# One encoder layer with attention and two of eight experts: values without ones, a second set of buffers, another order on GpSimd

**Trace summary.** The page is one execution under the profiler, slowest core; times in us unless marked ns, Lnnn a source line. Parts: engine busy times, 40 slices in busy tenths (PEclk is TensorE's granted clock), DMA queues, the critical chain, the costliest instruction groups (busy, mean ns, idle before and its releaser), DMA issues.

```text
span 1087.3 us, 21367 instructions
## 1 busy us (share of the span) xinstructions
PE 891.4 (82%) x6870; PEld 566.9 (52%) x6870; DVE 715.6 (66%) x1660; ACT 584.1 (54%) x1078; POOL 452.0 (42%) x522
## 2 busy tenths in 40 slices
PE   4777869884777778878786798968998999999996
PEld 2544423231242323323241586757886778888875
DVE  6453688775548778787875285657774666666664
ACT  2544537563748667676767272525453345454553
POOL 2000003323434555647463736345456444545341
PEclk9898988787579887879787799899998999999999
DMA  9887757763575747484724542213232222323221
GB/s 207 276 266 260 256 194 222 230 172 100 171 221 153 211 133 213 128 226 126 220 80 129 204 92 59 46 26 82 44 46 44 43 50 45 56 46 53 39 43 24
DMA packets 149224, 142.35 MB, mean 131 GB/s; under 512 B 41888, under 2 KB 127776, under 8 KB 148992
## 3 DMA queue, kind: packets, MB, share of 16 engines
q1 hardware_dynamic: 117856, 97.92, 31.0%
q0 software_dynamic: 15680, 18.95, 10.8%
q10 hardware_dynamic: 15584, 24.12, 6.8%
HBM read 87.50 MB, written 53.19 MB: 129 GB/s over the span
## 4 chain that ended last, share of the span: by engine, by line
PE 39%; DVE 17%; DMA 14%; issue 11%; SPq 10%; ACT 4%; DVEq 2%; POOL 1%; another core or an unknown queue 1%; ACTq 0%; POOLq 0%
PE banks L730 14%; PE banks L747 12%; SPq L1824 5%; DMA arena<-in_L_ffn_w 4%; DMA qk_parts<-weights 3%; PE banks L664 3%; PE banks L652 2%; PE banks L609 2%; DVE arena L1464 2%; DVE arena L1179 2%; DVE arena L1177 2%; DMA late_weights<-arena 2%; PE banks L594 2%; DVE arena L1462 1%; DVE arena L1027 1%
## 5 line engine op out<-in xcount | busy, mean ns | idle before, releaser
L954 ACT ACTIVATE arena<-banks,arena 128x256 f32<-128x256 f32 (+1 forms) x312 | 152.0, 543 | 218.8 <-issue 121.5
L730 PE MATMUL banks<-arena,weights 128*128 128x256 f16 (+1 forms) x1872 | 211.4, 267 | 18.3 <-issue 17.4
L747 PE MATMUL banks<-weights,arena 128*128 x1704 | 202.0, 278 | 15.6 <-DVE arena L1464 15.6
L1645 POOL DMA_INDIRECT out<-arena x71 | 117.3, 1652 | 211.8 <-DVE arena L1475 127.1
L730 PEld LDWEIGHTS banks<-arena,weights 128*128 x1872 | 173.1, 98 | 51.2 <-issue 24.4
L747 PEld LDWEIGHTS banks<-weights,arena 128*128 128x128 f16 x1704 | 167.5, 100 | 42.1 <-issue 19.4
L609 PE MATMUL banks<-arena 50*128 50x128 f16 (+3 forms) x512 | 126.3, 348 | 42.2 <-ACT arena L880 14.9
L1462 DVE TENSOR_SCALAR arena<-arena 128x512 f16<-128x512 f32 (+1 forms) x156 | 74.2, 476 | 84.5 <-ACT arena L954 70.2
L581 PE MATMUL banks<-arena 48*128 48x128 f16 (+3 forms) x512 | 101.5, 343 | 32.3 <-DVE arena L1177 20.7
L609 PEld LDWEIGHTS banks<-arena 50*128 50x128 f16 x512 | 38.0, 102 | 153.5 <-issue 52.9
L1464 DVE SCALAR_TENSOR_TENSOR arena<-arena 128x512 f16<-128x512 f32 (+1 forms) x156 | 112.2, 719 | 5.5
(11 more groups left out here) (179 smaller groups left out, 1330.5 us busy)
## 6 DMA issues: line engine op xcount, KB each, us to landing
weights<-in_L_ffn_w ACTq DMA_DIRECT2D x16, 1024.0 KB, 8.1
arena<-in_L_ffn_w SPq DMA_DIRECT2D x32, 512.0 KB, 5.1
qk_parts<-weights SPq DMA_DIRECT2D x96, 128.0 KB
arena<-qk_parts SPq DMA_DIRECT2D x128, 96.0 KB, 3.5
v_rows<-weights SPq DMA_DIRECT2D x8, 1024.0 KB, 9.2
weighed_values<-arena SPq DMA_DIRECT2D x32, 256.0 KB
token_rows<-arena SPq DMA_DIRECT2D x12, 512.0 KB, 4.3
weights<-in_L_attn_x ACTq DMA_DIRECT2D x8, 512.0 KB, 8.4
```

The source lines that it names most:

```text
L730: m = pe.matmul(bank[:, c * TILE:c * TILE + WIDTH[j]], w1[:, k, wp, f:f + P], xp[:, k, 0:WIDTH[j]], start=(i == 0), stop=(i == len(terms) ...
L747: m = pe.matmul(bank[:, c * D:(c + 1) * D], hp[:, f, c * P:(c + 1) * P], w2[:, f // (FC // 2), wp, f % (FC // 2), :], start=(f == 0 and i ...
L954: m = act.activation(h_32[r % 2][:, c, 0:WIDTH[j]], banks[:, 1 + c2, c * TILE:c * TILE + WIDTH[j]], ACT.Gelu, bias=b1_now[j % 2][:, 2 * c2 ...
L1645: g.indirect_dma_start(acc_dram[:, :], bass.IndirectOffsetOnAxis(slot_of(j, c), 0), y[j % 2][:, c, :], None, compute_op=ALU.add).then_inc( ...
```

**Timings so far.**

- median of 3 runs: 1087.86 us (1086.61 to 1093.52)
- the profiled execution: 1089.15 us, its span 1087.3 us
- busy share of the span: PE 82%, DVE 66%, ACT 54%, POOL 42%
- mean DMA rate: 131 GB/s
- PE busy, 900 to 1000 us: 100.00 of 100 us

**Task.**

```python
def attention(x):                      # x is layernormed; B=8, S=512, D=256
    q, k, v = split_heads(x @ W_qkv + b_qkv)
    scores = jnp.einsum('bhqd,bhkd->bhqk', q, k) * 16 ** -0.5
    attn = jax.nn.softmax(jnp.where(causal, -jnp.inf, scores), axis=-1)
    return merge_heads(jnp.einsum('bhqk,bhkd->bhqd', attn, v)) @ W_out + b_out

def experts(x):
    xn = layernorm(x) * gamma + beta
    probs = softmax(xn @ gate_w)
    w, idx = jax.lax.top_k(probs, 2)
    w = w / w.sum(-1, keepdims=True)   # cw: w spread over the 8 experts
    h = jax.nn.gelu(jnp.einsum('bld,edh->eblh', xn, w1) + b1, approximate=False)
    out_e = jnp.einsum('eblh,ehd->ebld', h, w2) + b2
    return jnp.einsum('ble,ebld->bld', cw, out_e) + x

x = x + attention(layernorm(x))
x = x + experts(x)
```

**Patch.** Values go to DRAM and come back without the ones, so a row of a batch has 256 values in place of 512, and within each group of four heads the heads alternate. The ones stand in the SBUF tiles for good: GpSimd writes them once, into the second tile at the start and into the first one (which lies in lent room of the weights) after the first maxima of the expert weights are known. The stationary operand of the weighing is a slice with a stride of four. The parts of queries and keys have two sets of buffers, by the batch's parity, each with its own semaphores. On GpSimd's timetable the split of the maxima comes 6 ticks earlier, the reduction over partitions (a stage of its own now) 14 ticks later, VectorE's second half of the scales 12 ticks later, and the add of the bias 18 ticks later. The second scatter of a tile doesn't wait for the first one in the first 21 tiles.

```diff
@@ -125,7 +125,7 @@
         qk_dram = dram("qk_parts", (2, B, H, 3, HD, T), F16)
-        v_dram = dram("v_rows", (B, T, H, 2 * HD), F32)
+        v_dram = dram("v_rows", (B, T, H, HD), F32)
         o_dram = dram("weighed_values", (2, P, T), F32)
@@ -185,9 +185,13 @@
         p_T = [area.take(HG * PT_LEN, h=HG, c=PT_LEN) for area in (lent, a2)]
-        v_one = [area.take(TT * HG * 2 * HD, t=TT, h=HG, d=2 * HD) for area in (lent, a2)]
-        LENT = -(-(HG * PT_LEN + TT * HG * 2 * HD) // HALF)
+        V_WIDE, V_LEN = 2 * HG * HD, TT * 2 * HG * HD
+        v_one = [area.take(V_LEN) for area in (lent, a2)]
+        v_blocks = [x[:, 0:TT * V_WIDE].rearrange("p (t d) -> p t d", t=TT) for x in v_one]
+        LENT = -(-(HG * PT_LEN + V_LEN) // HALF)
         assert LENT == late_dram.shape[0] and LENT * HALF == 3 * EW // 2
@@ -232,8 +236,8 @@
         qk_full = [a1.take(T) for _ in range(2)]
-        qk_part = [a1.take(2 * T // 2, F16, s=2, t=T) for _ in range(2 * KC)]
-        v_out = a1.take(2 * TT * D, t=TT, h=H, d=2 * HD)
+        qk_part = [[a1.take(2 * T // 2, F16, s=2, t=T) for _ in range(2 * KC)] for _ in range(2)]
+        v_out = a1.take(TT * D, t=TT, d=D)
         moments_1 = [a1.take(2 * TT * 6, t=2 * TT, s=6) for _ in range(2)]
@@ -308,7 +312,7 @@
             if u + 1 < UNITS:
-                at(base - 8, "top_split", u + 1)
+                at(base - 14, "top_split", u + 1)
                 at(base + 5, "top_turn", u + 1)
@@ -333,7 +337,8 @@
         at(8 * 36 + 60, "find_scales", 0)
-        at(8 * 36 + 80, "find_scales_2", 0)
+        at(8 * 36 + 74, "all_tops", 0)
+        at(8 * 36 + 92, "find_scales_2", 0)
         split_ticks = [392 + 32 * i for i in range(LENT)]
@@ -349,7 +354,7 @@
             at(base + 142, "load_again", b)
-            at(base + 168, "with_bias", b)
+            at(base + 186, "with_bias", b)
             base += 78 if b == B - 1 else 8
@@ -484,6 +489,14 @@
+        def qk_stored(c, b):
+            return sem(f"qk_store{c}_{b % 2}"), 48 * (b // 2 + 1)
+        def v_and_ones(u, kt, h):
+            return v_blocks[u % 2][:, kt, h:V_WIDE:HG]
         def gathered_in(j):
@@ -642,6 +655,7 @@
                 if kt == W_ORDER[0]:
+                    w.wait_ge(sem("ones_set"), 1)
                     w.wait_ge(sem(f"v_in{u % 2}"), 16 * (u // 2 + 1))
@@ -649,7 +663,7 @@
                     a, width = PT_AT[kt], T - kt * P
-                    m = pe.matmul(banks[32 * h:32 * h + 32, O_BANK, kt * P:T], v_one[u % 2][:, kt, h, :],
+                    m = pe.matmul(banks[32 * h:32 * h + 32, O_BANK, kt * P:T], v_and_ones(u, kt, h),
                                   p_T[u % 2][:, h, a:a + width], start=(kt == W_ORDER[0]), stop=(kt == W_ORDER[-1]),
@@ -826,9 +840,9 @@
                     w.wait_ge(sem("qk_made"), number + 1)
-                    if b > 0:
-                        w.wait_ge(sem(f"qk_store{c}"), 48 * b)
-                    act.activation(qk_part[c][:, 0, :], banks[:, 5 + c % 2, :], ACT.Identity, bias=b_qk[:, c:c + 1],
+                    if b >= 2:
+                        w.wait_ge(*qk_stored(c, b - 2))
+                    act.activation(qk_part[b % 2][c][:, 0, :], banks[:, 5 + c % 2, :], ACT.Identity, bias=b_qk[:, c:c + 1],
                                    scale=scale)
@@ -1003,7 +1017,8 @@
                     for c in range(2 * KC):
-                        w.wait_ge(sem(f"qk_store{c}"), 48 * B)
+                        w.wait_ge(*qk_stored(c, B - 2))
+                        w.wait_ge(*qk_stored(c, B - 1))
                     w.wait_ge(sem("v_store"), 16 * B)
@@ -1108,10 +1123,11 @@
                         w.wait_ge(sem("v_store"), 16 * b)
-                    v.tensor_tensor(v_out[:, 2 * half:2 * half + 2, :, 0:HD],
-                                    banks[:, (4, 7)[half], :].rearrange("p (s h d) -> p s h d", s=2, h=H),
-                                    b_v.rearrange("p (h d) -> p h d", h=H).unsqueeze(1).broadcast_to([P, 2, H, HD]),
-                                    ALU.add).then_inc(sem("v_added"), 1)
+                    v.tensor_tensor(
+                        v_out[:, 2 * half:2 * half + 2, :].rearrange("p s (g d h) -> p s g h d", g=NG, h=HG),
+                        banks[:, (4, 7)[half], :].rearrange("p (s g h d) -> p s g h d", s=2, g=NG, h=HG),
+                        b_v.rearrange("p (g h d) -> p g h d", g=NG, h=HG).unsqueeze(1).broadcast_to(
+                            [P, 2, NG, HG, HD]), ALU.add).then_inc(sem("v_added"), 1)
                 for c in range(2 * KC):
@@ -1120,7 +1136,7 @@
                     w.wait_ge(sem("qk_full"), number + 1)
-                    both(qk_part[c][:, 1, :], qk_full[number % 2], qk_part[c][:, 0, :], ALU.subtract).then_inc(
+                    both(qk_part[b % 2][c][:, 1, :], qk_full[number % 2], qk_part[b % 2][c][:, 0, :], ALU.subtract).then_inc(
                         sem("qk_low"), 1)
@@ -1569,9 +1585,13 @@
             g.partition_all_reduce(Q_ALL, Q_OWN, P, bass.bass_isa.ReduceOp.max).then_inc(sem("qk_all"), 1)
+            g.memset(v_blocks[1][:, :, HG * HD:V_WIDE], 1.0)
             for s in range(4):
-                g.memset(k_st[s], float(2 ** SHIFT))
-            g.memset(v_out[:, :, :, HD:2 * HD], 1.0).then_inc(sem("memory_set"), 1)
+                m = g.memset(k_st[s], float(2 ** SHIFT))
+            m.then_inc(sem("memory_set"), 1)
+            w.wait_ge(sem("tops"), 2 * LATE)
+            g.memset(v_blocks[0][:, :, HG * HD:V_WIDE], 1.0).then_inc(sem("ones_set"), 1)
@@ -1640,7 +1660,8 @@
                 for c in range(CHUNKS[j]):
-                    if j + c > 0:
+                    if j > 0 and (c == 0 or PART_OF[j] >= ALL):
                         w.wait_ge(sem("added"), 16 * (CHUNKS_TO[j] + c))
@@ -1656,7 +1677,7 @@
                     place(*n)
-                elif stage == "find_scales":
+                elif stage == "all_tops":
                     w.wait_ge(sem("own_tops"), 1)
@@ -1712,8 +1733,8 @@
                 w.wait_ge(sem("memory_set"), 1)
-                w.wait_ge(sem(f"qk_store{g // 2}"), 48 * (b + 1))
-                w.wait_ge(sem(f"qk_store{KC + g // 2}"), 48 * (b + 1))
+                w.wait_ge(*qk_stored(g // 2, b))
+                w.wait_ge(*qk_stored(KC + g // 2, b))
                 for j in range(PAIR):
@@ -1727,9 +1748,9 @@
                 w.wait_ge(sem("tops"), 2 * LATE)
-                sp.dma_start(v_one[u % 2].rearrange("p t h d -> p t (h d)"),
+                sp.dma_start(v_blocks[u % 2][:, :, 0:HG * HD],
                              v_dram[b].rearrange("(t p) h d -> p t (h d)", p=P)[
-                                 :, :, g * HG * 2 * HD:(g + 1) * HG * 2 * HD]).then_inc(sem(f"v_in{u % 2}"), 16)
+                                 :, :, g * HG * HD:(g + 1) * HG * HD]).then_inc(sem(f"v_in{u % 2}"), 16)
@@ -1817,12 +1838,12 @@
                         sp.dma_start(v_dram[b].rearrange("(t p) h d -> p t (h d)", p=P),
-                                     v_out.rearrange("p t h d -> p t (h d)")).then_inc(sem("v_store"), 16)
+                                     v_out).then_inc(sem("v_store"), 16)
                     w.wait_ge(sem("qk_low"), 2 * KC * b + c + 1)
...
                     for block, part in enumerate(((0, 1, 0), (0, 0, 1))[which]):
-                        sp.dma_start(qk_dram[which, b, head:head + P // HD, block, :, :], qk_part[c][:, part, :]).then_inc(
-                            sem(f"qk_store{c}"), 16)
+                        sp.dma_start(qk_dram[which, b, head:head + P // HD, block, :, :], qk_part[b % 2][c][:, part, :]).then_inc(
+                            qk_stored(c, b)[0], 16)
                     if (b, c) == (B - 1, 2):
```

**Outcome.** Run time went down by 2.3%.

The kernel after takes 1064.39 us (median of 10 runs, 1056.2 to 1070.15), the kernel before in its own ten runs 1088.24 us. The ratio is 0.9771 with a 95% interval of 0.9735 to 0.9807: about 24 us, 2.3% faster.

What follows compares the result with a forecast made beforehand. Transfers were taken to pace the projection stage, 4 MB a batch at 265 GB/s. From 1087.9 us it took off 17 (projection), 8 (stall at the reduction) and 1 (later bias add): about 1062 us, between 1048 and 1076.

Steps and rivals of the forecast that it cites:

- The pace of the stage: Projection stage: 4 MB a batch at 265 GB/s take 15.1 us and set the pace; 3.5 MB take 13.2 us.
- The whole front: Projection stage, smaller value stores and second buffers together: eight batches give 15 to 20 us, taken as 17.
- The second set of buffers: Projection stage: a second set for query and key parts removes ScalarE's 54.3 us wait for the previous batch's stores.
- the better overlap: Projection stage: overlapping transfers better perhaps brings a batch from 13.2 us to 12.5 us.
- The reduction: GpSimd near 250 us: split of the maxima ahead of the reduction over partitions saves 8 us of TensorE's 11.9 us stall.
- The experts: Outside the one stall at the reduction: the later add of the bias gives about 1 us in the other batches.
- the sum for GpSimd: GpSimd's new order: 8 us from the stall at the reduction and about 1 us from the later bias add.
- What was counted as nothing: Scatters that no longer wait, attention's smaller value loads and strided weight columns: each taken as worth nothing.

**Why the prediction was right in size, and where its steps missed.**

**The outcome and its main cause.** The forecast was 1062 us, the measured time 1064.4, and the change is 24 us faster. The main cause is that the ones no longer travel through DRAM in the projection stage, where engines waited for transfers and bytes cost time. With 512 KB for each batch put back, from a tile that no engine waits for, the kernel took 1073.5 us, 9.1 us more than the kernel after; with the values stored twice it took 1073.9. The first weighing, which was 14.5 us earlier in the kernel after, lost 9.2 and 7.1 us of that in the two traces. The new order on GpSimd gives another 9 us: with GpSimd's order and the scatters' waits put back as before, the kernel took 1073.6 us, and the scatters' waits alone change nothing (1064.9 us). Some 5 us of the 24 are in neither sum by these medians; by the ratios to the kernel before, in which the bytes cost 10 and 13 us and the order 11 us, of 25 us in all, it is 1 to 4 us. What is left lies in the projection stage as far as the traces show, and its cause is open: no run held the old bytes and one set of part buffers together, so with the larger stores the second set can have been worth something.

**The pace of the stage, right in its direction and near in size.** The step was 4 MB for each batch at 265 GB/s, 15.1 us, falling to 13.2 us with 3.5 MB. The stores of values started 15.5 us apart before and 13.8 us apart after, which is 1.7 us for each batch, against the 1.9 of the step. With a MB of 1024 KB, as the page counts, the step itself gives 15.8 and 13.8 us. With 512 KB for each batch put back, in either way, the stores started 14.9 us apart, so that bytes are about two thirds of these 1.7 us. The step also took the rate as fixed, and from 72 to 105 us it fell from 265 to 246 GB/s. The whole front (smaller stores and second set together) was forecast at 17 us. It gave 14.5 us up to the first weighing in the kernel after, 16.1 us there when it stood alone, and 13 us in the time then.

**The second set of buffers, wrong.** The step was that the second set takes ScalarE's 54.3 us of waiting away and lets the stores overlap better, down to 12.5 us for each batch. It did take the wait away, and nothing came of it once the stores were smaller: with one set again the kernel took 1062.0 us, and its first weighing came at 151.2 us, against 153.8 with two. The waiting moved to other engines: with two sets VectorE waits 18.3 us for the store of values and TensorE 11.9 us for VectorE, and with one set VectorE's wait is 7.5 us. Giving VectorE a second tile of values, with one set of part buffers, took those 7.5 us away too and left the time at 1061.2 us. Without the better overlap the sum for the front would have been 8 times 1.9, or 15 us, closer than the 17 taken.

**The reduction, half right.** The step was that the split of the maxima gets ahead of the reduction and that 8 us of TensorE's stall of 11.9 us go. The split did not get ahead. In the timetable the reduction comes at tick 8*36 + 74 = 362, and the split of the maxima of unit 9, whose stall this was, at 8*48 - 14 = 370, so GpSimd still did the reduction first. What went from between the two is the add of the bias (2.33 us) and two masks (1.08 and 1.46 us), and the stall fell from 11.9 to 6.3 us, by 5.6. With the old order put back it was 10.1 us, and in the six traces with the new order 6.3 to 7.7. What is left of it is GpSimd's idle time around the reduction, which the move did not touch: from the last operation ahead of the reduction to the first split behind it, GpSimd did nothing but the reduction's 0.39 us in the 13.2 us after the change (226.6 to 239.8 us). Reading the two ticks in the diff would have shown that the split stays behind.

**The experts, missed.** The step was that the order is worth 1 us outside that one stall. From the first to the last product with the experts' first weights, the kernel before and the one with GpSimd's old order put back needed about 460 us (459.2 and 460.4), and all six traced kernels with the new order between 451.1 and 454.8, whatever else was changed in them. These 5 us or so made up for the stall that shrank by less than forecast, and so the sum for GpSimd, 9 us, came out as measured (9.2 us) by luck: two errors cancel. What in the order does it is open. The last add of the bias falls among the gathers and scatters of the first tiles, and it is 18 ticks later now. GpSimd waited 8.8 us in all for the input that these adds need, six times, and no longer waits for it; no run moved the adds alone.

**What was counted as nothing.** The scatters were counted as nothing, and with their waits put back the time is 1064.9 us. The strided weight columns of the weighing were counted as nothing too. Their loads did get slower, from a median of 109 ns to 142 ns for 32 columns. The Trainium skill, "SBUF — State Buffer", section "Door 1: The DMA port swizzle", says that repeated reads within one 16-byte line run at full rate and that a step to a new line costs; 4-byte values in every fourth place make such a step each time, and the loads in this trace agree. No loss shows in attention: from the first weighing to the last with values in the lent tile it took 434.7 us before (168.3 to 603.0) and 431.8 after (153.8 to 585.6). The value loads now come in 256-byte pieces. By the Trainium skill, "DMA: Bandwidth & Descriptors", section "Specifications", pieces below 512 bytes run under the full rate; attention shows no loss from it, and no run here changed the piece alone. The one price that the prediction didn't name is VectorE's add of the values' bias, which writes in the new order and takes 1082 ns at a median in place of 679, twice in each batch. Whether this costs time in the stage is open.

**What to carry to other kernels.**

When several engines all wait for transfers in one stage, compare the bytes of a round with the rate that the window shows before adding buffers: here 4 MB at 265 GB/s was nearly the round, 12% fewer bytes gave most of the gain of the stage, and a second set for the parts of queries and keys only moved the wait once the bytes were fewer. Count a wait that a change removes as gain only if what stands behind it has room. Where two changes aim at one stage, undo each of them alone and both together: here the kernel with the old bytes and one set of buffers, on GpSimd's new order, was not run, and up to 5 us stay without a cause. And where engines walk a timetable, compare the new ticks of an operation with those of the one it is to overtake: a move of 6 ticks does not pass a neighbour that itself stays ahead.

**What the runs showed of the hardware.**

The weight load of 32 four-byte columns took 109 ns at a median with the columns side by side, before:

```profile
L652 PEld LDWEIGHTS banks<-weights x512: 106/109/178, 168.3 to 602.6; 128*32 128x32 f32 x171
```

and 142 ns with them 16 bytes apart, after:

```profile
L666 PEld LDWEIGHTS banks<-weights x512: 134/142/178, 153.8 to 585.2; 128*32 128x32 f32 x171
```

The reduction over partitions shows as 0.39 us busy on GpSimd, but much more of the engine's order goes by around it. In all eight traces a record MODIFY_POOL_CONFIG of GpSimd's sequencer (POOLq) stands ahead of it and then 5.8 to 6.7 us of idle time; behind it stands another such record, ahead of the first operation that isn't a mask, and then 6.9 to 7.6 us of idle time with nothing that the operation waited for. In the kernel after, these are the two records, each with the line of the operation that it stands ahead of:

```profile
L1682 POOLq MODIFY_POOL_CONFIG  x2: 13/13/13, 226.8 to 226.8; - x2
```

```profile
L1602 POOLq MODIFY_POOL_CONFIG  x4: 12/47/83, 101.3 to 232.8; - x4
```

So the reduction took GpSimd 13 us (226.8 to 239.8), not 0.4. Before the change, one mask of 1.08 us ran within that time.

The rate of the DMA engines in the projection stage was not fixed. It was 277 GB/s from 72 to 105 us when the values were stored twice, and 246 in the kernel after, so 0.5 MB more in each batch put the first weighing 7 to 9 us back, where a fixed rate of 265 GB/s gives 15.

VectorE's add of 512 values in each partition took 679 ns at a median when it wrote 16 values side by side, and 1082 ns when it wrote them 16 bytes apart (both medians over 16 adds).
